# Dividing by the softmax sums after the mixing instead of before it, in a graph attention layer

## The chip, the cores and the metric

One core of a Trainium2 chip. The metric is the device time of one execution in microseconds (us), the median of the timed runs. The kernel handles 16 graphs of 1024 nodes with 512 features and 8 heads, all in float32 accuracy (matmuls take operands that are split into a high and a low part).

## The reference, cut to what matters

```python
q = (inputs @ Wq + bq).reshape(bs, n, 8, 64)        # k and v alike
logits = jnp.einsum('bqhd,bkhd->bhqk', q, k) / np.sqrt(64)
logits = jnp.where((adj > 0)[:, None], logits, -1e9)
attn = jax.nn.softmax(logits, axis=-1)
out = jnp.einsum('bhqk,bkhd->bqhd', attn, v).reshape(bs, n, 512)
out = jax.nn.relu(out @ Wo + bo)
x = _layernorm(x + out)
```

## The kernel before

A first stage, `project` (about 1100 us), makes q, k and v of all graphs and puts them in DRAM. The second, `attend`, is the one in which the change lies. Both are written engine by engine: each engine runs its own list of instructions in order, and semaphores (`until(engine, semaphore, ...)`) join the lists. Nothing is reordered by a planner; what stands ahead on an engine's list runs ahead.

`attend` works in units: one head of one graph is a unit, and a unit has T = 4 steps. A step t holds two tiles of 128 queries by 1024 keys, e = 0 and e = 1. Every engine's list is made of slots, one per step, and within slot t each engine works on a step that is a fixed number ahead or behind:

- PE: `scores(t + 2)` (twelve matmuls into two PSUM tiles `score[0]` and `score[1]`, four banks, one set only), then, in slots 0 and 1 of a unit, half of the mixing of the unit before (`mix`, 16 blocks of keys in CHUNKS = 2 parts), and in slot 3 one output projection (`project_out`, bias and twelve matmuls into `outp`, which is the first bank of `mixed`).
- DVE: `mask_and_max(t + 1, e)` for both tiles (adds the mask, moves the scores to SBUF and takes the row's maximum; this frees the score banks for the next `scores`), then `turn(t, e)` for both (32x32 block transposes into `prob_t`), and in slot 2 the `moments` of a finished output tile.
- ACT: `exponential(t + 1, e)` with the rows' sums, `keep_halves` (two copies of `mixed` to SBUF, in slot 2), `split_high`, `clip`, and `normalise(t + 1)` for the second tile.
- POOL: `invert(t + 1)` (the reciprocal of the sums by a power of -1), `normalise(t + 1)` for the first tile, `add_odd` once per pair of heads, `split_low`, `add_x`, `finish`, and the masks of the next graph.
- SP issues all DMAs in order: `load_qk`, `load_v`, `load_adj`, `load_x`, `store`.

`prob` has a ring of RING = 2 steps for both tiles. The transposed probabilities `prob_t` have two units. The keys that mixing sums over lie in two halves of the PE columns, so `mixed` holds an even and an odd half, which POOL's `add_odd` adds once per pair of heads. Output tile o is projected in slot 39 + 4 (o % 8), counted from the start of its graph, so its work overlaps the next graph's. After the first two graphs a loop of six turns runs two graphs (64 slots) in each; the last two are written out.

Of the kernel before, what the change touches and what calls it, by code (L numbers as in the profile page):

```python
# [4 lines left out]
F32 = mybir.dt.float32  # L5
# [302 lines left out]
def attend(nc, x, adj, wo, bo, qk_all, v_all, out):  # L308
# [14 lines left out]
    CHUNKS = 2  # L323
    CW = PAIRED // CHUNKS
# [37 lines left out]
    with ExitStack() as ctx:  # L362
# [19 lines left out]
        neg_one = sb("neg_one", [P, 2], F32)  # L382
# [38 lines left out]
        normed = [sem("normed_first"), sem("normed_second")]  # L421
# [20 lines left out]

        def att_part(par, h):

            return att[h % 2 * HD:(h % 2 + 1) * HD, par, h // 2, :].rearrange("p (t i r) -> p i t r", t=QT, i=KB)
# [4 lines left out]
        def mixed_part(odd):  # L450
            return mixed[odd * HD:(odd + 1) * HD, :, 0:QT * BLK].rearrange("p i (t r) -> p i t r", t=QT)
# [5 lines left out]
        def _(sp):  # L457
# [13 lines left out]
            def load_v(b, u, quarters):  # L471
                until(sp, part_mixed, b, UNITS * CHUNKS, (u - 1) * CHUNKS)
                sp.nop(nofuse=True)
                for i in quarters:
                    sp.dma_start(v_block[i * BLK:(i + 1) * BLK, u % 2, :, :],
                                 v_all[one(b + u // UNITS), u % HEADS, :, :, :].rearrange("o c j d -> c (o j) d")
                                 ).then_inc(v_in[u % 2], 16)

# [29 lines left out]
            def slot(b, par, t):  # L508
# [18 lines left out]
        def _(pool):  # L527
# [3 lines left out]
            nc.gpsimd.memset(neg_one[:, :], -1.0).then_inc(consts, 1)  # L531

# [11 lines left out]
            def invert(b, t):  # L544
                until(pool, exped, b, TILES, 2 * (t + 1))
                nc.gpsimd.tensor_tensor(row_inv[:, t % RING, :], row_sum[:, t % RING, :], neg_one[:, :], ALU.pow  # L546
                                        ).then_inc(inverted, 1)

            def normalise(b, t):

                until(pool, inverted, b, STEPS, t + 1)
                pool.nop(nofuse=True)
                part = prob[:, t % RING, 0, :]
                nc.gpsimd.tensor_scalar(part, part, row_inv[:, t % RING, 0:1], 1.0, ALU.mult, ALU.mult  # L554
                                        ).then_inc(normed[0], 1)

            def add_odd(b, par, g):

                until(pool, halves_kept, b, 2 * UNITS, 4 * (g + 1))
                part = att[:, par ^ (g // PAIRS & 1), g % PAIRS, :]  # L560
                nc.gpsimd.tensor_tensor(part, part, att_odd[:, :], ALU.add).then_inc(att_kept, 1)  # L561
# [29 lines left out]
            pool.wait_ge(consts, 4)  # L591

            def slot(b, par, t):
                if there(b, t + 1, STEPS):
# [231 lines left out]
```

## Time and profile before

| what | value |
|---|---|
| median of 3 runs | 4086.59 us (4084.77 to 4089.41) |
| the profiled execution's own time | 4092.45 us |
| its span (first to last instruction) | 4090.7 us |
| busy over the span | PE 86%, DVE 70%, ACT 59%, POOL 46% |
| mean granted TensorE clock | 0.911 of full speed |

In the profile, L624 is `scores`, L640 `mix`, L652 and L655 `project_out`, L755 `mask_and_max`, L765 `turn`, L772 and L775 `moments`, L680 `exponential`, L686 and L554 the two `normalise`, L546 `invert`, L561 `add_odd`, L696 and L698 `keep_halves`. The granted clock is given as a share of 2.4 GHz; 0.50 is the other level, 1.2 GHz. In a row of the timeline, what stands in brackets at the end is how long the engine had been idle just before, and who released it.

### The profile page before, as it was taken

What the parts mean: (1) busy time and instruction counts of PE and PEld (TensorE: products, weight loads), DVE (VectorE), ACT (ScalarE), POOL (GpSimd) and SP (SyncE); (2) the same over time, 40 slices, a digit from 0 to 9 for tenths busy, and PEclk for the clock granted to TensorE, in tenths of its full rate; (3) what the DMA queues carried; (4) which work ended last, traced back from release to release, by engine and by line L of the source; (5) the groups of instructions that cost most, each with busy time, mean ns of one, the idle gap of its engine ahead of it and who ended that gap; (6) DMA issues with size and microseconds to landing.
All of it is one profiled execution on the core that took longest, in us unless ns stands there. A gap on an engine that the chain in (4) does not pass through costs nothing.

```text
span 4090.7 us, 115459 instructions
## 1 busy us (share of the span) xinstructions
PE 3519.6 (86%) x45184; PEld 2617.1 (64%) x45184; DVE 2854.2 (70%) x3757; ACT 2411.9 (59%) x3368; POOL 1880.8 (46%) x2104
## 2 busy tenths in 40 slices
PE   8999999999757888888887888888788888888885
PEld 6888888888645556665665666566566656666654
DVE  3333333333278898888888888788788888889991
ACT  2222222222166777776777777677677777777782
POOL 0000000000034666666666666666666666667665
PEclk9999999999878998888888888888888888889898
DMA  6565656565575776766676767676667666777661
GB/s 209 185 192 184 200 175 200 175 200 176 174 160 130 171 174 161 175 163 158 162 173 147 177 161 171 149 176 163 158 164 175 161 161 161 174 167 170 156 142 54
DMA packets 367025, 683.33 MB, mean 167 GB/s; under 512 B 167552, under 2 KB 167552, under 8 KB 333696
## 3 DMA queue, kind: packets, MB, share of 16 engines
q1 hardware_dynamic: 366464, 675.95, 65.0%
q8 instruction: 339, 5.55, 0.6%
q14 instruction: 222, 1.82, 0.2%
HBM read 474.48 MB, written 201.33 MB: 165 GB/s over the span
## 4 chain that ended last, share of the span: by engine, by line
PE 33%; issue 16%; DVE 12%; POOL 9%; ACT 2%; DMA 1%; DVEq 0%; POOLq 0%; SPq 0%; ACTq 0%
PE score L624 14%; PE mixed L640 10%; PE mixed L655 8%; DVE prob L755 5%; DVE prob_t L765 5%; POOL row_inv L546 2%; PE mixed L652 2%; DVE stats L772 1%; POOL prob L554 1%; POOL z L573 1%; ACT prob L680 1%; POOL att L561 1%; POOL att_lo L565 1%; POOL mask L539 1%; DMA prob_t<-in_adj_dram 1%
## 5 line engine op out<-in xcount | busy, mean ns | idle before, releaser
L624 PE MATMUL score<-k_part,q_part 64*128 64x512 f32 x6144 | 997.1, 464 | 511.2 <-DVE neg_max L755 488.9
L755 DVE CUSTOM_DVE_ANT_0 prob<-score,mask 128x1024 f32<-128x1024 f32 x1024 | 1210.8, 1220 | 258.1 <-PE score L624 195.9
L765 DVE STREAM_TRANSPOSE prob_t<-prob 128x1024 f32<-128x1024 f32 x1024 | 1212.7, 1223 | 130.1 <-POOL prob L554 129.9
L680 ACT ACTIVATE prob<-prob,neg_max 128x1024 f32<-128x1024 f32 x1024 | 1165.9, 1139 | 81.2 <-DVE neg_max L755 79.6
L624 PEld LDWEIGHTS score<-k_part,q_part 64*128 64x128 f32 x6144 | 625.1, 214 | 829.0 <-DVE neg_max L755 557.0
L640 PE MATMUL mixed<-prob_t,v_block 32*64 32x256 f32 x32768 | 961.6, 381 | 2.5 <-DVE prob_t L765 2.5
L686 ACT ACTIVATE prob<-prob,row_inv 128x1024 f32<-128x1024 f32 x512 | 590.6, 1154 | 503.0 <-POOL row_inv L546 503.0
L640 PEld LDWEIGHTS mixed<-prob_t,v_block 32*64 32x64 f32 x32768 | 736.5, 133 | 208.1 <-issue 104.7
L546 POOL TENSOR_TENSOR row_inv<-row_sum,neg_one 128x2 f32<-128x2 f32 x512 | 360.4, 704 | 891.7 <-ACT prob L680 891.7
L224 ACT ACTIVATE out_qk<-bank,bias_qk 128x512 fp32r<-128x512 f32 x256 | 176.2, 689 | 807.8 <-PE bank L184 794.7
L554 POOL TENSOR_SCALAR prob<-prob,row_inv 128x1024 f32<-128x1024 f32 x512 | 577.1, 1127 | 90.2 <-POOL row_inv L546 90.2
L528 POOL MEMSET bias_pad<- 128x512 f32 x1 | 0.5, 526 | 1099.6 <-POOLq L54 1099.6
L272 DVE SCALAR_TENSOR_TENSOR out_qk<-bank,bias_qk,out_qk 128x512 fp32r<-128x512 f32 x256 | 191.7, 750 | 428.5 <-ACT out_qk L224 428.3
L184 PE MATMUL bank<-xt_hi,w_hi 128*128 128x512 f32 x1024 | 281.3, 396 | 17.6 <-DVE w_lo L288 17.6
L184 PE MATMUL bank<-xt_lo,w_hi 128*128 128x512 f32 x1024 | 281.3, 396 | 0.0
L184 PE MATMUL bank<-xt_hi,w_lo 128*128 128x512 f32 x1024 | 281.2, 396 | 0.0
L280 DVE TENSOR_TENSOR out_v<-bank,bias_v 128x512 f32<-128x512 f32 x128 | 88.5, 692 | 241.9 <-PE bank L184 237.3
L184 PEld LDWEIGHTS bank<-xt_hi,w_hi 128*128 128x128 f32 x1024 | 192.5, 188 | 64.6 <-issue 17.6
L184 PEld LDWEIGHTS bank<-xt_hi,w_lo 128*128 128x128 f32 x1024 | 192.5, 188 | 47.2
L184 PEld LDWEIGHTS bank<-xt_lo,w_hi 128*128 128x128 f32 x1024 | 192.5, 188 | 47.2
L655 PE MATMUL mixed<-wo_hi,att_hi 128*128 128x512 f32 x512 | 200.8, 530 | 0.0
L680 ACT ACTIVATION_READ_ACCUMULATOR prob<-prob,neg_max 128x1 f32 x1024 | 192.7, 188 | 0.0
(47 smaller groups left out, 3250.9 us busy)
## 6 DMA issues: line engine op xcount, KB each, us to landing
qk_all<-out_qk SPq DMA_DIRECT2D x256, 512.0 KB, 2.8
k_part<-qk_all SPq DMA_DIRECT2D x256, 512.0 KB, 7.9
v_block<-v_all SPq DMA_DIRECT2D x512, 256.0 KB, 6.8
q_part<-qk_all SPq DMA_DIRECT2D x256, 256.0 KB, 6.1
adj_in<-in_adj_dram SPq DMA_DIRECT2D x120, 512.0 KB, 6.8
x_raw<-in_x_t_dram SPq DMA_DIRECT2D x32, 1024.0 KB, 7.2
v_all<-out_v SPq DMA_DIRECT2D x512, 64.0 KB, 1.7
x_res<-in_x_dram SPq DMA_DIRECT2D x128, 256.0 KB, 7.4
```

Source lines behind the costliest of these rows:

```text
L184: last = nc.tensor.matmul(out, lhs, rhs, start=n == 0, stop=n == len(terms) - 1)
L224: nc.scalar.activation(out_qk[:, m % QK_RING, 0, :], bank[n % BANKS][:, :], ACT.Identity, bias=bias_qk[:, which, pair:pair + 1]).then_inc( ...
L272: nc.vector.scalar_tensor_tensor(out=out_qk[:, m % QK_RING, 1, :], in0=bank[n % BANKS][:, :], scalar=bias_qk[:, which, pair:pair + 1], in1 ...
L546: nc.gpsimd.tensor_tensor(row_inv[:, t % RING, :], row_sum[:, t % RING, :], neg_one[:, :], ALU.pow).then_inc(inverted, 1)
L554: nc.gpsimd.tensor_scalar(part, part, row_inv[:, t % RING, 0:1], 1.0, ALU.mult, ALU.mult).then_inc(normed[0], 1)
L624: last = nc.tensor.matmul(score[e][:, cols], q_part[rows, u % 2, a, s * P:(s + 1) * P], k_part[rows, u % 2, c, cols], start=n == 0, stop=n ...
L640: last = nc.tensor.matmul(mixed[cols, i, 0:QT * BLK], v_block[rows, u % 2, 2 * j + odd, :], prob_t[rows, u % 2, 2 * j + odd, :, :, :] .rea ...
L655: last = nc.tensor.matmul(outp, parts[a][:, g, :], w[c][:, g, :], start=False, stop=n == len(terms) - 1)
L680: nc.scalar.activation(part, part, ACT.Exp, bias=neg_max[:, t % RING, e:e + 1], scale=-1.0, accum_out=row_sum[:, t % RING, e:e + 1]).then_ ...
L686: nc.scalar.activation(part, part, ACT.Copy, scale=row_inv[:, t % RING, 1:2]).then_inc(normed[1], 1)
L755: nc.vector.tensor_tensor_reduce(out=prob[:, t % RING, e, :], in0=score[e][:, :], in1=mask[:, par ^ (t // STEPS), t % T + T * e, :], scale ...
L765: nc.vector.transpose(prob_t[:, u % 2, :, e, t % T, :], prob[:, t % RING, e, :].rearrange("p (j c) -> p j c", j=FJ)).then_inc(turned, 1)
```

## The change

The probabilities are no longer normalised. The unnormalised exponentials are transposed and mixed; the reciprocals of the rows' sums multiply the mixed values afterwards. Mixed values have the queries along the free axis, while the sums lie along the partitions, so the reciprocals are brought there in a round trip: POOL takes the power of a unit's eight columns at once, DVE transposes them (32x32 blocks), SP writes the four pieces to `inv_all` in DRAM and reads the row back, broadcast to 64 partitions, into `inv_b`; POOL's `combine` adds the odd half and multiplies by `inv_b`. Around it:

- The first tile's probabilities have one buffer instead of two, the second tile's still two. DVE's slot is now both masks of step t + 1, `turn(t, 1)`, `turn(t + 1, 0)`: the first tile is turned a step earlier. In slot 0 the small transpose `turn_inv` follows.
- Mixing is cut in three parts, of 6, 6 and 4 of the 16 blocks, in slots 0, 1 and 2.
- `keep` has four copies instead of two, in slot 3: the first bank of both halves ahead of the second exponential, the other three banks after it. `project_out` waits for the first two copies only.
- `split_high` and `split_low` come one slot later (one ahead of the projection); `add_odd`, now `combine`, moves from slot 2 to slot 5 of a pair's eight.
- v is loaded two slots later. SP has the stores of the reciprocals in slot 1 and their load in slot 2.

```diff
-    CHUNKS = 2
-    CW = PAIRED // CHUNKS
+    CUTS = (0, 6, 12, 16)
+    CHUNKS = len(CUTS) - 1
+    PIECES = 4
-        prob = sb("prob", [P, RING, 2, N], F32)
+        prob_first = sb("prob_first", [P, N], F32)
+        prob_second = sb("prob_second", [P, RING, N], F32)
-        row_sum = sb("row_sum", [P, RING, 2], F32)
-        row_inv = sb("row_inv", [P, RING, 2], F32)
+        row_sum = sb("row_sum", [P, 2, QT], F32)
+        row_inv = sb("row_inv", [P, BLK], F32)
+        inv_t = sb("inv_t", [P, BLK], F32)
+        inv_b = sb("inv_b", [P, N], F32)
 # SP
+            def store_inv(b, u):
+                until(sp, inv_turned, b, UNITS, u + 1)
+                sp.nop(nofuse=True)
+                until(sp, att_kept, b, PAIRS, u // 2 - PAIRS + 1)
+                sp.nop(nofuse=True)
+                for i in range(KB):
+                    sp.dma_start(inv_row(b, u)[:, :, i, :].rearrange("o c r -> (o c) r"),
+                                 inv_t[i * BLK:i * BLK + QT, :]).then_inc(inv_out, 16)
+            def load_inv(b, u):
+                until(sp, inv_out, b, UNITS * KB * 16, (u + 1) * KB * 16)
+                sp.nop(nofuse=True)
+                until(sp, att_kept, b, PAIRS, u // 2)
+                sp.nop(nofuse=True)
+                sp.dma_start(inv_b[u % 2 * HD:(u % 2 + 1) * HD, :],
+                             inv_row(b, u).rearrange("o c i r -> o (c i r)").to_broadcast([HD, N])).then_inc(inv_in, 16)
-                u, e = (t + 2) // T, (t + 2) % T
+                u, e = t // T, t % T
                 if e < 2 and there(b, u, UNITS) and not (b is FIRST and u < 1):
                     load_v(b, u, (2 * e, 2 * e + 1))
+                u = (t - 5) // T
+                if (t - 5) % T == 0 and there(b, u, UNITS):
+                    store_inv(b, u)
+                u = (t - 6) // T
+                if (t - 6) % T == 0 and there(b, u, UNITS):
+                    load_inv(b, u)
 # POOL
-            def invert(b, t): ...
-            def normalise(b, t): ...
-            def add_odd(b, par, g): ...
+            def invert(b, u):
+                until(pool, exped, b, TILES, 2 * T * (u + 1))
+                until(pool, inv_turned, b, UNITS, u)
+                nc.gpsimd.tensor_tensor(row_inv[:, 0:QT], row_sum[:, u % 2, :], neg_one[:, :], ALU.pow
+                                        ).then_inc(inverted, 1)
+            def combine(b, par, g):
+                part = att[:, par ^ (g // PAIRS & 1), g % PAIRS, :]
+                until(pool, halves_kept, b, PIECES * UNITS, 2 * PIECES * (g + 1))
+                nc.gpsimd.tensor_tensor(part, part, att_odd[:, :], ALU.add).then_inc(odd_added, 1)
+                until(pool, odd_added, b, PAIRS, g + 1)
+                until(pool, inv_in, b, UNITS * 16, (g + 1) * 32)
+                nc.gpsimd.tensor_tensor(part, part, inv_b[:, :], ALU.mult).then_inc(att_kept, 1)
+                if t % T == T - 1 and there(b, t // T, UNITS):
+                    invert(b, t // T)
-                if t % (2 * T) == 2 and there(b, g, PAIRS):
-                    add_odd(b, par, g)
-                for o in outs_of(b, t, -2):
+                if t % (2 * T) == T + 1 and there(b, g, PAIRS):
+                    combine(b, par, g)
+                for o in outs_of(b, t, -1):
                     split_low(b, par, o)
 # PE
-                for j in range(c * CW, (c + 1) * CW):
+                for j in range(CUTS[c], CUTS[c + 1]):
 # ACT (keep, of one half and one range of banks, waits for the whole mixing)
-            def normalise(b, t): ...
+                keeping = t % T == CHUNKS and there(b, u, UNITS)
+                if keeping:
+                    keep(b, par, u, 0, True)
+                    keep(b, par, u, 1, True)
                 for o in outs_of(b, t, 1):
                     clip(b, o)
                 if there(b, t + 1, STEPS):
                     exponential(b, t + 1, 1)
+                if keeping:
+                    keep(b, par, u, 0, False)
+                    keep(b, par, u, 1, False)
-                for o in outs_of(b, t, -2):
+                for o in outs_of(b, t, -1):
                     split_high(b, par, o)
 # DVE
-                until(dve, turned, b, TILES, 2 * (t - RING) + e + 1)
+                until(dve, turned, b, TILES, 2 * (t - RING) + 2 if e else 2 * (t - 1) + 1)
             def turn(b, t, e):
-                until(dve, normed[e], b, STEPS, t + 1)
+                until(dve, exped, b, TILES, 2 * t + e + 1)
+            def turn_inv(b, u):
+                until(dve, inverted, b, UNITS, u + 1)
+                until(dve, inv_out, b, UNITS * KB * 16, u * KB * 16)
+                nc.vector.transpose(inv_t[:, :], row_inv[:, :]).then_inc(inv_turned, 1)
-                for e in range(2):
-                    if t >= 0 and there(b, t, STEPS):
-                        turn(b, t, e)
+                if t >= 0 and there(b, t, STEPS):
+                    turn(b, t, 1)
+                if there(b, t + 1, STEPS):
+                    turn(b, t + 1, 0)
+                u = t // T - 1
+                if t % T == 0 and there(b, u, UNITS):
+                    turn_inv(b, u)
```

## Rows read from the trace of the kernel before

**Rows 1.** Windows: length, busy of PE, PEld, DVE, ACT, POOL, PEclk, DMA share, GB/s.
```profile
2000.00:2500.00 500.00, 420.07 (x6976) 301.92 (x6974) 430.38 (x577) 374.19 (x531) 326.19 (x364) 0.88 0.70 165
```

**Rows 2.** Timeline (start, us): first and last of 119 unit marks; one loop jump.
```profile
1360.19 0.51 PE L652 MATMUL mixed<-bias_pad,ones 128*128 128x512 f32 x1
...
3997.61 0.47 PE L652 MATMUL mixed<-bias_pad,ones 128*128 128x512 f32 x1 [2.31 <-ACT att_odd L698]
...
2215.61 1.23 DVE L755 CUSTOM_DVE_ANT_0 prob<-score,mask 128x1024 f32<-128x1024 f32 x1 [8.86 <-issue]
```

**Rows 3.** Timeline of one unit, PE and DVE.
```profile
2010.83 1.65 PE L624 MATMUL score<-k_part,q_part 64*128 64x512 f32 x12
...
2012.41 3.71 PE L640 MATMUL mixed<-prob_t,v_block 32*64 32x256 f32 x128
...
2016.05 1.65 PE L624 MATMUL score<-k_part,q_part 64*128 64x512 f32 x12
...
2017.95 1.23 DVE L755 CUSTOM_DVE_ANT_0 prob<-score,mask 128x1024 f32<-128x1024 f32 x1 [0.56 <-PE score L624]
...
2020.24 2.37 DVE L765 STREAM_TRANSPOSE prob_t<-prob 128x1024 f32<-128x1024 f32 x2
...
2021.28 1.66 PE L624 MATMUL score<-k_part,q_part 64*128 64x512 f32 x12
...
2022.53 0.65 DVE L772 BATCH_NORM_STATS2 stats<-z 128x6 f32<-128x512 f32 x1
...
2024.03 1.23 DVE L755 CUSTOM_DVE_ANT_0 prob<-score,mask 128x1024 f32<-128x1024 f32 x1 [0.56 <-issue]
...
2026.46 2.93 PE L624 MATMUL score<-k_part,q_part 64*128 64x512 f32 x12 [3.53 <-DVE neg_max L755]
```

**Rows 4.** Waits of the attention stage: total us, times, longest.
```profile
PE score L624 <- DVE neg_max L755: 476.2, 149, 8.1
...
DVE prob L755 <- PE score L624: 195.9, 256, 2.2
...
DVE prob_t L765 <- POOL prob L554: 120.0, 134, 3.4
```

**Rows 5.** Windows: of all engines the first three, of PE alone the last two.
```profile
1425.59:1445.65 20.06, 16.98 (x319) 12.31 (x317) 18.49 (x26) 15.90 (x24) 14.12 (x17) 1.00 0.71 161
...
2029.32:2051.00 21.68, 18.55 (x320) 13.44 (x318) 19.29 (x26) 17.02 (x24) 15.55 (x17) 0.89 0.70 163
...
1240.64:1243.25 2.61, 0.00 (x0) 0.00 (x1) 2.38 (x4) 1.82 (x3) 0.68 (x1) 1.00 0.95 195
...
2044.50:2045.00 0.50, 0.39 (x4) 1.00 1.25 246
...
2046.50:2047.00 0.50, 0.00 (x0) 0.94 0.61 131
```

**Rows 6.** Groups by line in the attention stage: busy us, mean ns | idle before.
```profile
L680 ACT ACTIVATE prob<-prob,neg_max 128x1024 f32<-128x1024 f32 x1016 | 1156.8, 1139 | 78.7 <-DVE neg_max L755 77.1
...
L686 ACT ACTIVATE prob<-prob,row_inv 128x1024 f32<-128x1024 f32 x509 | 587.2, 1154 | 487.4 <-POOL row_inv L546 487.4
L554 POOL TENSOR_SCALAR prob<-prob,row_inv 128x1024 f32<-128x1024 f32 x509 | 572.5, 1125 | 89.6 <-POOL row_inv L546 89.6
L546 POOL TENSOR_TENSOR row_inv<-row_sum,neg_one 128x2 f32<-128x2 f32 x509 | 357.7, 703 | 868.4 <-ACT prob L680 868.4
...
L680 ACT ACTIVATION_READ_ACCUMULATOR prob<-prob,neg_max 128x1 f32 x1016 | 191.2, 188 | 0.0
...
L561 POOL TENSOR_TENSOR att<-att,att_odd 128x1024 f32<-128x1024 f32 x64 | 153.0, 2390 | 7.3 <-ACT att_odd L698 7.3
...
L696 ACT ACTIVATE att<-mixed 64x1024 f32<-64x1024 f32 x128 | 130.8, 1022 | 56.6 <-PE mixed L640 56.3
```

**Rows 7.** Waits of DVE for its own transpose, attention stage: total us, times, longest.
```profile
DVE prob L755 <- DVE prob_t L765: 1.1, 4, 0.3
```

**Rows 8.** DMA issues: KB each, median us from issue to landing.
```profile
v_all<-out_v SPq DMA_DIRECT2D x512, 64.0 KB, 1.7
...
bias_v<-in_L_gnn_bv_dram SPq DMA_DIRECT2D x1, 256.0 KB, 7.6
```

More of the change, by code:

```diff
@@ L305, in _, with attend @@
             batch(ROUNDS - 1, 1, last=True)
-def attend(nc, x, adj, wo, bo, qk_all, v_all, out):
+def attend(nc, x, adj, wo, bo, qk_all, v_all, inv_all, out):
     FIRST, LAST = 0, BATCH - 1
@@ L420, in attend @@
         inverted = sem("inverted")
[L421 removed]
+        inv_turned = sem("inv_turned")
+        inv_out = sem("inv_out")
+        inv_in = sem("inv_in")
+        odd_added = sem("odd_added")
         turned = sem("turned")
@@ L649, in project_out @@
                 until(pe, att_lo_done, b, QT, o + 1)
-                until(pe, halves_kept, b, 2 * UNITS, 2 * (out_slot(o) // T if b is not LAST else min(out_slot(o) // T, UNITS)))
+                u = out_slot(o) // T - 1
+                until(pe, halves_kept, b, PIECES * UNITS, PIECES * u + 2 if there(b, u, UNITS) else PIECES * UNITS)
                 parts, w = (att_hi, att_lo), (wo_hi, wo_lo)
@@ L678, in exponential @@
                 until(act, masked, b, TILES, 2 * t + e + 1)
-                part = prob[:, t % RING, e, :]
-                nc.scalar.activation(part, part, ACT.Exp, bias=neg_max[:, t % RING, e:e + 1], scale=-1.0,
-                                     accum_out=row_sum[:, t % RING, e:e + 1]).then_inc(exped, 1)
-            def normalise(b, t):
-                until(act, inverted, b, STEPS, t + 1)
-                part = prob[:, t % RING, 1, :]
-                nc.scalar.activation(part, part, ACT.Copy, scale=row_inv[:, t % RING, 1:2]).then_inc(normed[1], 1)
@@ new lines, in exponential, with keep @@
+                if t % T == 0 and e == 0:
+                    until(act, inverted, b, UNITS, u - 1)
+                n = t % T + T * e
+                nc.scalar.activation(prob(t, e), prob(t, e), ACT.Exp, bias=neg_max[:, t % RING, e:e + 1], scale=-1.0,
+                                     accum_out=row_sum[:, u % 2, n:n + 1]).then_inc(exped, 1)
+            def keep(b, par, u, odd, first):
+                if odd == 0 and first:
+                    if b is FIRST and u == 0:
+                        act.wait_ge(wo_lo_done, 2)
+                    until(act, part_mixed, b, UNITS * CHUNKS, (u + 1) * CHUNKS)
+                    if u % UNITS == 0:
+                        until(act, att_lo_done, b, QT, (u // UNITS - 1) * QT)
+                if odd == 1 and first and u % 2 == 0:
+                    until(act, odd_added, b, PAIRS, u // 2)
+                i = slice(0, 1) if first else slice(1, KB)
+                to = odd_part(u % HEADS) if odd else att_part(par ^ (u // UNITS & 1), u % HEADS)
+                nc.scalar.activation(to[:, i], mixed_part(odd, i), ACT.Copy).then_inc(halves_kept, 1)
@@ L720, in slot @@
                 u = t // T - 1
-                if t % T == 2 and there(b, u, UNITS):
-                    keep_halves(b, par, u)
+                keeping = t % T == CHUNKS and there(b, u, UNITS)
+                if keeping:
+                    keep(b, par, u, 0, True)
+                    keep(b, par, u, 1, True)
                 for o in outs_of(b, t, 1):
@@ L726, in slot @@
                     exponential(b, t + 1, 1)
-                for o in outs_of(b, t, -2):
+                if keeping:
+                    keep(b, par, u, 0, False)
+                    keep(b, par, u, 1, False)
+                for o in outs_of(b, t, -1):
                     split_high(b, par, o)
-                if there(b, t + 1, STEPS):
-                    normalise(b, t + 1)
             rounds(act, slot)
@@ L798, in build @@
     qk_all = nc.dram_tensor("qk_all", (BATCH, PAIRS, P, 4, N), F32, kind="Internal").ap()
+    inv_all = nc.dram_tensor("inv_all", (HEADS, QT, KB, BLK), F32, kind="Internal").ap()
     v_all = nc.dram_tensor("v_all", (BATCH, HEADS, BLK, FJ, HD), F32, kind="Internal").ap()
     project(nc, xt, wq, bq, wk, bk, wv, bv, qk_all, v_all)
-    attend(nc, x, adj, wo, bo, qk_all, v_all, out)
+    attend(nc, x, adj, wo, bo, qk_all, v_all, inv_all, out)
 _INS = ['x', 'x_t', 'adj', 'L0_gnn_Wq', 'L0_gnn_bq', 'L0_gnn_Wk', 'L0_gnn_bk', 'L0_gnn_Wv', 'L0_gnn_bv',
```

48 lines of the change are left out of this document (14 added, 34 removed).

## The prediction

> **What bounds the kernel now.** I first read the windows by stage. Only the attention stage can change. No engine is full there: in 500 us PE is busy for 420, DVE for 430, ACT for 374, POOL for 326, and the mean granted clock is only 0.88 [rows 1]. Next I took the length of one unit (one head, four steps). Counted from project_out's bias matmul, 118 units lie between 1360.19 and 3997.61 us; in them the loop jumps back six times, each time with a DVE stall as the 8.86 us shown [rows 2]. That makes (2637.4 - 6 x 8.86) / 118 = **21.90 us per unit**.
>
> Then one unit in order of time [rows 3]. PE works without a pause from 2010.83 through scores, half a mix, scores, half a mix, to the scores at 2021.28. These two steps take 10.45 us, 5.22 each: 1.58 of scores (2010.83 to 2012.41) and 3.64 of mix. Then PE stands for 3.53 us, because the next scores need the score banks, and DVE comes to free them only after two transposes, the moments and two masks (2020.24 to 2026.46). So a unit has a stretch in which PE sets the end (5.22 a step against 4.58 of DVE work) and one in which DVE does. Over the stage PE waits 476.2 us for DVE (149 times, 3.2 us each), DVE 195.9 us for PE, and a transpose 120.0 us for POOL's normalise [rows 4].
>
> The third reading matters most. The unit from 1425.59 to 1445.65 ran wholly at a granted clock of 1.00 (2.4 GHz) and took 20.06 us; a usual one (2029.32 to 2051.00) had 0.89 and took 21.68. The fall belongs to the pause: PE did its last work just before 2044.9, and the clock fell to the other level (1.2 GHz) near 2046.9, still in the pause [rows 5]. The scores behind such a pause take 2.93 us instead of 1.65 [rows 3]. **So most of the 1.84 us between 21.90 and 20.06 are the price of the fall, and the pause of the third step causes it.** A normalise of 1.1 us on two engines that aren't full is worth little by itself.
>
> **The change, part by part.** The steps of a unit are called 0 to 3 (t % 4); amounts are per unit.
>
> 1. *Normalise removed.* ACT loses 4 x 1.154, POOL 4 x (1.125 + 0.703) us [rows 6]. Neither bounds. On the path it frees DVE's 120.0 us of waiting, 0.9 per unit; that wait lies just behind the pause, where DVE would also wait for slow scores, so I give it no gain of its own.
>
> 2. *First tile turned one step earlier.* A step of DVE remains two masks and two transposes, 2.29 + 2.29 = 4.58 us (2017.95 to 2022.53) [rows 3]. New: turn(t+1, 0) waits for the exponential of the same step. This starts when the first mask ends (1.2 us) and takes 1.14 + 0.19 [rows 6], so it is over near 2.55 us; DVE comes to the transpose at 2.29 + 1.15 = 3.4. Slack 0.9, nothing paid. The copies and the clip in steps 3 and 0 stand behind the first exponential, so it holds there too; if ACT were later, DVE would wait with the next mask and PE's scores queued behind it.
>
> 3. *One buffer for the first tile.* The next step's mask now waits for the transpose just ahead of it on its own engine. The trace has only four such waits, 1.1 us in all, 0.3 at most [rows 7]. Bounds 0 and 0.38; I take 0.25, near the mean. It shows in two of four steps, since the moments (step 2) and the new small transpose (step 0) stand between in the others: 0.5 us. The Trainium skill (VectorE: DVE Perf Modes, "The DRAIN you can't avoid") says that a semaphore between DVE instructions costs nothing extra; by it these 0.5 us would be 0 and the time some 60 us less. The waits of [rows 7] speak against it.
>
> 4. *The small transpose of the reciprocals* has 1/32 of a large one's columns: between 0.04 and 0.19 (a one-column instruction on ACT), 0.1 taken. It waits for POOL's invert, issued a step earlier, whose power over 8 columns lies between the 0.70 of 2 columns [rows 6] and four times that, 2.8; 1.4 taken. It can start when the unit's last exponential and split_low are through, some 7 us before DVE asks. Hidden.
>
> DVE then needs 4 x 4.58 + 0.94 (moments: 2022.53 to 2024.03 less 0.56 idle) + 0.5 + 0.1 = 19.9, and about 0.1 for that 0.56, which some units have: **20.0** (19.4 to 20.5).
>
> 5. *Mix in three parts* (6, 6, 4 of 16 blocks instead of 8, 8): 7.28 us in all become 2.73, 2.73, 1.82. PE at full clock: 1.58 + 2.73 = 4.3 in steps 0 and 1, 3.4 in step 2, and in step 3 scores and project_out. The full-clock unit has PE busy for 16.98 [rows 5], so project_out takes 16.98 - 4 x 1.58 - 7.28 = 3.4 and step 3 takes 5.0. DVE's steps are 4.6 to 4.9. The loop from mask to scores (2024.03 to 2026.46, 2.43) and on to the mask (2016.05 to 2017.95, 1.90) is 4.33, so PE may be 0.4 late without cost. At full clock PE no longer bounds. **The pause of step 2 becomes 4.58 + 0.94 + 0.1 - 3.4 = 2.2 us.**
>
> 6. *Four copies instead of two* on ACT: by columns they cost the same 2 x 1.02; two more instructions add between nothing and 2 x 1.02; 0.4 taken, by the 0.19 of the one-column instruction [rows 6]. The first two end some 0.6 us before project_out asks for their bank. Hidden; if not, project_out is late by the difference, with 0.4 of slack.
>
> 7. *POOL's combine* makes a second pass of 2.39 us per pair [rows 6], against 2 x 7.3 us freed. Hidden.
>
> 8. *DMAs and SP.* Four stores of 1 KB and one broadcast load of 256 KB. Neither has a row: the nearest are the stores of v, 1.7 us to landing, and bias_v, the same kind of broadcast, 7.6 [rows 8]. Invert, transpose, stores and load make some 14 us from the unit's last exponential; combine asks for the result two to three steps after that, and project_out needs it in time only once a graph. On SP, behind the wait for the small transpose, stand a store of z and the loads of q and k, which wait for later scores anyway; the load of the reciprocals waits for the previous combine, with adj and x queued behind it, needed two steps later. v's loads, two steps later, keep three steps. Hidden; bytes grow by 0.26 on 3.6 MB (165 GB/s x 21.9 us).
>
> 9. *The tail.* A reciprocal, a normalise and a transpose go (0.7 + 1.15 + 1.15), a second pass and two copies' overhead come (2.39 + 0.4): nothing, -5 to +6. The round trip there runs beside 7.3 us of mix and the copies.
>
> **The sum.** It remains whether a pause of 2.2 us still makes the clock fall. Pauses of 3.1 nearly always do. One of 2.61 at 1240.64 did not, the clock stayed at 1.00 through it; but the fall shown came after 2.05 us without work [rows 5]. I take it that half of the units fall. A fall then costs the scores' 1.28 us (2.93 - 1.65) less the slack of 0.4, so 0.85, and little of project_out: 0.9 in all (0.5 to 1.7; today 1.84, without slack). Half of that gives 20.0 + 0.45 = 20.45 per unit, and 128 x (21.90 - 20.45) = 186 us less. The profiled execution has 4092.45 us around its span of 4090.7, 5.9 above the median; against the median, 4086.6 - 186 = **3900 us**.
>
> **The rivals.**
> - *The clock never falls*: 20.0 per unit, 128 x 1.9 = 243 less, 3843 us. For it: the pause of 2.61 us. Against: the fall after 2.05 us. Chance 0.2.
> - *It falls in every unit, or DVE's new waits lie at their upper bounds*: 20.9 to 21.2 per unit, 3960 to 3997. A longer DVE step also lengthens the pause. 0.17.
> - *It doesn't do what it says; the pause stays*, because a late exponential holds DVE beside the copies: only POOL's 120 us go, and 0.6 per unit come (77), about 4040; with 0.4 us more waiting per unit, no change. 0.06.
> - *Slower: the DMA engines become the bound.* Their share is 0.70 [rows 1], 15.3 us of a unit. By bytes the broadcast adds 1.1. But if it held all of them for its whole 7.6 us [rows 8], a unit would need 22.9: +128 us, 4215. It decides from 6.6 us on (21.9 - 15.3). Against it: the other 3.6 MB pass in 15.3 us. 0.07.
>
> **How the numbers follow.** 0.5 for 3900 (its own range 3870 to 3940). The range takes in the first rival and most of the second: 3830 to 3990. A measurement of this kernel can tell about 0.2% (8 us) from no change. Faster: 0.5 + 0.2 + 0.17 + 0.03 = 0.90; same 0.02; slower 0.08 (the last rival and a little of the third).
>
> **What would show it.** The pause before the slow scores near 2.2 us; the granted clock of the stage above 0.92; DVE busy for over 465 of 500 us; DVE's wait for PE at less than half; some 550 us less of ACT and of POOL over the stage. Wrong would be: units of 22 us; DVE waiting for ACT ahead of its transposes; POOL waiting for the reciprocals; PE waiting for q, k or v; a clock still at 0.88 with shorter pauses.

## The result and the profile after

The changed kernel takes **3857.9 us** (median of four runs, 3849.8 to 3863.4) against 4085.7 for the kernel before in the same comparison: ratio 0.944, 95% interval 0.9422 to 0.9458. The forecast was 3900, range 3830 to 3990. The profiled execution took 3858.39 us around a span of 3856.6, which is 234.1 less than before.

The same 500 us window as [rows 1], now of the kernel after (length, busy of PE, PEld, DVE, ACT, POOL, PEclk, DMA share, GB/s):

```profile
2000.00:2500.00 500.00, 433.67 (x7602) 303.10 (x7600) 466.64 (x648) 311.08 (x527) 250.11 (x240) 0.95 0.81 191
```

DVE went from 430 to 467 of 500 us and is now the engine that is nearly full. ACT and POOL fell by 63 and 76. The granted clock went from 0.88 to 0.95. DMA's share is higher, at 0.81, since the same data and the broadcast pass in less time.

The timeline of the kernel after, first and last of the 119 unit marks and one loop jump, against [rows 2] (start, us, engine, line, tile, shape, and in brackets the wait before it):

```profile
1326.68 0.50 PE L689 MATMUL mixed<-bias_pad,ones 128*128 128x512 f32 x1
...
2114.16 1.23 DVE L795 CUSTOM_DVE_ANT_0 prob_first<-score,mask 128x1024 f32<-128x1024 f32 x1 [5.74 <-issue]
...
3765.77 0.47 PE L689 MATMUL mixed<-bias_pad,ones 128*128 128x512 f32 x1 [1.82 <-POOL att_lo L602]
```

From these marks a unit's length follows. I take the mean of all 113 intervals between marks that hold no loop jump, in every kernel below: **21.97 us before, 20.47 after**. Between the marks there are five jumps, not the six that the prediction counts. With five, its own division gives (2637.4 - 5 x 8.9) / 118 = 21.97 instead of 21.90.

The 234 us come from four places:

| place | us less | forecast |
|---|---|---|
| 118 units between the marks, 1.49 each | 176 | 171 (1.45 each) |
| five loop jumps: excess of their units 9.1 before, 4.6 after | 22 | 0 |
| before the first mark (1360.19 against 1326.68) | 33.5 | about 14 (9.5 units) |
| after the last mark (93.1 against 90.8) | 2.3 | about 0 |

One unit of the kernel after, PE and DVE in order of time (against [rows 3]):

```profile
2001.82 1.23 DVE L795 CUSTOM_DVE_ANT_0 prob_first<-score,mask 128x1024 f32<-128x1024 f32 x1
...
2006.61 1.23 DVE L795 CUSTOM_DVE_ANT_0 prob_first<-score,mask 128x1024 f32<-128x1024 f32 x1
...
2011.20 0.17 DVE L813 STREAM_TRANSPOSE inv_t<-row_inv 128x32 f32<-128x32 f32 x1
...
2011.40 1.23 DVE L795 CUSTOM_DVE_ANT_0 prob_first<-score,mask 128x1024 f32<-128x1024 f32 x1
...
2013.84 1.66 PE L660 MATMUL score<-k_part,q_part 64*128 64x512 f32 x12 [0.31 <-DVE neg_max L795]
...
2016.20 1.22 DVE L795 CUSTOM_DVE_ANT_0 prob_first<-score,mask 128x1024 f32<-128x1024 f32 x1
...
2020.22 1.98 PE L676 MATMUL mixed<-prob_t,v_block 32*64 32x256 f32 x64
...
2024.21 2.72 PE L660 MATMUL score<-k_part,q_part 64*128 64x512 f32 x12 [2.02 <-DVE neg_max L795]
...
2027.11 1.23 DVE L795 CUSTOM_DVE_ANT_0 prob_first<-score,mask 128x1024 f32<-128x1024 f32 x1 [0.67 <-PE score L660]
```

From 2001.82 to 2016.20 three steps follow each other every 4.79 us, set by DVE. PE now waits 0.3 us at a step where it used to be the late one. The pause of step 2 is 2.02 us where it was 3.53 in the unit shown before (over all units the median is 2.02 against 3.11). But the scores behind it still take 2.72 us, because the clock had fallen.

Windows around the end of that pause, all engines first, then PE alone (length, busy, PEclk, DMA share, GB/s):

```profile
2022.19:2024.21 2.02, 0.01 (x2) 0.00 (x0) 2.02 (x5) 1.08 (x2) 1.77 (x4) 1.00 0.96 223
```
```profile
2024.00:2024.50 0.50, 0.28 (x2) 0.99 0.89 336
2024.50:2025.00 0.50, 0.50 (x4) 0.50 1.02 393
```

The clock is at 1.00 (2.4 GHz) through the pause and at 0.50 (1.2 GHz) just after PE has started again. Of the pauses of 2.0 to 2.4 us, 46 of 94 were followed by a fall, and of those of 1.5 to 2.0 us, 12 of 24. Before, it was 101 of 106 pauses of 2.8 to 3.2 us.

Waits of the attention stage after (total us, times, longest), against [rows 4] and [rows 7]:

```profile
PE score L660 <- DVE neg_max L795: 353.5, 319, 5.3
DVE prob_first L795 <- PE score L660: 74.2, 120, 1.3
...
DVE inv_t L813 <- POOL row_inv L588: 0.5, 1, 0.5
DVE prob_first L795 <- DVE prob_t L805: 0.2, 1, 0.2
```

PE's waits are more in number but shorter, DVE's wait for PE fell from 195.9 to 74.2, and the wait of the transposes for POOL's normalise (120.0) is gone. The small transpose practically never waits. Nothing on this list is a new wait that costs what was gained.

### The profile page after: what moved, and what is told of

Its sections match the earlier page's. It is cut to its first block, busy times and chain, and to the rows that moved or that the text cites. A ratio compares the mean times of both kernels' runs of the same rounds, so it can differ in the third digit from the quotient of the medians.

```text
span 3856.6 us, 114835 instructions
## 1 busy us (share of the span) xinstructions
PE 3403.1 (88%) x45184; PEld 2496.2 (65%) x45184; DVE 2861.8 (74%) x3885; ACT 1909.8 (50%) x3112; POOL 1318.1 (34%) x1273
## 4 chain that ended last, share of the span: by engine, by line
DVE 32%; issue 21%; PE 16%; DVEq 1%; DMA 1%; ACT 0%; POOL 0%; SPq 0%; POOLq 0%
DVE prob_t L805 15%; DVE prob_second L795 13%; PE score L660 8%; PE mixed L692 5%; PE mixed L676 2%; DVE stats L818 1%; DVE prob_first L795 1%; PE mixed L689 1%; DVE neg_max L795 1%; DVEq L34 1%; DMA prob_t<-in_adj_dram 1%; DVEq L794 0%; DMA k_part<-qk_all 0%; DVE mean_var L821 0%; ACT z L745 0%
## 5 line engine op out<-in xcount | busy, mean ns | idle before, releaser
L660 PE MATMUL score<-k_part,q_part 64*128 64x512 f32 x6144 | 926.0, 437 | 391.2 <-DVE neg_max L795 370.0
L720 ACT ACTIVATE prob_first<-prob_first,neg_max 128x1024 f32<-128x1024 f32 x512 | 588.5, 1150 | 922.6 <-DVE neg_max L795 920.8
L795 DVE CUSTOM_DVE_ANT_0 prob_first<-score,mask 128x1024 f32<-128x1024 f32 x512 | 627.1, 1225 | 145.4 <-PE score L660 78.2
L805 DVE STREAM_TRANSPOSE prob_t<-prob_second 128x1024 f32<-128x1024 f32 x512 | 635.0, 1240 | 0.0
L795 DVE CUSTOM_DVE_ANT_0 prob_second<-score,mask 128x1024 f32<-128x1024 f32 x512 | 624.6, 1220 | 0.0
L805 DVE STREAM_TRANSPOSE prob_t<-prob_first 128x1024 f32<-128x1024 f32 x512 | 615.9, 1203 | 0.0
L720 ACT ACTIVATE prob_second<-prob_second,neg_max 128x1024 f32<-128x1024 f32 x512 | 587.2, 1147 | 1.6
L610 POOL TENSOR_TENSOR z<-z,x_res 128x512 f32<-128x512 f32 x128 | 164.8, 1287 | 665.2 <-ACT z L745 660.7
L602 POOL TENSOR_TENSOR att_lo<-att,att_hi 128x512 fp32r<-128x512 f32 x128 | 163.5, 1278 | 530.9 <-ACT att_hi L740 530.9
L588 POOL TENSOR_TENSOR row_inv<-row_sum,neg_one 128x8 f32<-128x8 f32 x128 | 210.8, 1647 | 68.6 <-ACT prob_second L720 68.6
```

Of the source, the lines that this page charges most:

```text
L588: nc.gpsimd.tensor_tensor(row_inv[:, 0:QT], row_sum[:, u % 2, :], neg_one[:, :], ALU.pow).then_inc(inverted, 1)
L602: nc.gpsimd.tensor_tensor(att_lo[:, :, :], att_tile(par, o), att_hi[:, :, :].bitcast(F32), ALU.subtract).then_inc(att_lo_done, 1)
L610: nc.gpsimd.tensor_tensor(zo, zo, x_res[:, o % 2, :], ALU.add).then_inc(summed, 1)
L660: last = nc.tensor.matmul(score[e][:, cols], q_part[rows, u % 2, a, s * P:(s + 1) * P], k_part[rows, u % 2, c, cols], start=n == 0, stop=n ...
L720: nc.scalar.activation(prob(t, e), prob(t, e), ACT.Exp, bias=neg_max[:, t % RING, e:e + 1], scale=-1.0, accum_out=row_sum[:, u % 2, n:n + ...
L795: nc.vector.tensor_tensor_reduce(out=prob(t, e), in0=score[e][:, :], in1=mask[:, par ^ (t // STEPS), t % T + T * e, :], scale=-SCALE / SHR ...
```

## The experiments

All times are medians with three rounds; ratios are to the kernel before on the same chip, with the 95% interval.

**The two parts of the change, each alone.** The first experiment keeps the division behind the mix and goes back to two halves. (The four copies follow the cut and come one step earlier.)

```diff
-    CUTS = (0, 6, 12, 16)
+    CUTS = (0, 8, 16)
```

> The whole change, but with the mixing in two halves as before (and the copies one step earlier, where the mixing ends). Theory (the clock): PE has only the scores in step 2, the pause there grows to about 4 us (4.58 + 0.94 + 0.1 - 1.6), steps 0 and 1 are set by PE again (5.22), the clock falls in nearly every unit: 21.3 to 22 us per unit, 3980 to 4080 us, granted clock of the stage 0.88 to 0.90. Rival (what was gained is the normalise taken off ACT and POOL and the waits for it): stays within 30 us of the changed kernel, 3830 to 3890 us.

Measured: 4000.0 us, ratio 0.978 [0.976, 0.979], 21.40 us per unit, and a granted clock of 0.91 in the window shown further down, where 0.88 to 0.90 were expected. The second is the kernel before, with its normalise, and the mix in three parts.

```diff
-    CHUNKS = 2
-    CW = PAIRED // CHUNKS
+    CUTS = (0, 6, 12, 16)
+    CHUNKS = len(CUTS) - 1
...
-                for j in range(c * CW, (c + 1) * CW):
+                for j in range(CUTS[c], CUTS[c + 1]):
...
-                if t % T == 2 and there(b, u, UNITS):
-                    keep_halves(b, par, u)
+                keeping = t % T == CHUNKS and there(b, u, UNITS)
+                if keeping:
+                    keep(b, par, u, 0, True)
+                    keep(b, par, u, 1, True)
...
-                for o in outs_of(b, t, -2):
+                for o in outs_of(b, t, -1):
```

> The kernel before with the mixing in three parts alone (with the four copies, the later split, the later add of the odd half and the later loads of v that belong to it); the normalise stays where it was. Theory (the clock): the pause of step 2 shrinks to 2.2 to 2.6 us, so fewer falls; DVE still waits for POOL's normalise behind slow scores: 20.5 to 21.2 us per unit, 3880 to 3980 us. Rival (the normalise is what counts): 4060 to 4100 us, no change beyond 0.5%.

Measured: 3979.8 us, 0.973 [0.971, 0.975], 21.26 per unit. So each part alone gains: 0.57 us per unit without the normalise, 0.71 with three parts. Together they gain 1.50, more than the sum. Both times lie where the theory of the pause and its falls had them, the second at its upper edge (its unit is 0.06 beyond), and far from the rivals.

But the second doesn't bear out the theory's reason. Its pauses are longer than expected, 2.8 us in the median and not 2.2 to 2.6, and still fewer of them are followed by a fall: 20 of the 48 pauses of 2.8 to 3.2 us, where before it was 101 of 106 of the same length. So the length of a pause alone doesn't decide whether the clock falls; what else does, no run here tests. And neither experiment says yet what the gain is made of.

**Taking the clock's price away.** If falls of the clock are what the pause costs, then filling it with matmuls whose result is thrown away should give the price back. After, with twelve such matmuls in step 2:

```diff
+                if c == 2 and there(b, u, UNITS):
+                    if b is FIRST and u == 0:
+                        pe.wait_ge(wo_lo_done, 2)
+                    for n in range(12):
+                        fill = nc.tensor.matmul(mixed[:, 1, QT * BLK:HALF], ones[:, :], bias_pad[:, 0:QT * BLK],
+                                                start=True, stop=True)
+                    fill.then_inc(pause_filled, 1)
...
+                    until(act, pause_filled, b, UNITS, u + 1)
```

> The changed kernel, with 12 matmuls of 128x128 by 256 behind the third part of the mixing (their result goes to columns of PSUM that nobody reads), some 1.4 us in the pause of step 2. Theory (the clock): what is left of the pause is 0.6 us, the granted clock stays at 1.00, every unit takes the 19.8 us of those without a fall: 3858 - 128 x 0.6 = 3780 us (3765 to 3805). Rival (the falls are a companion of something else, such as DMA or DVE waits, and cost nothing by themselves): the clock rises, the time stays at 3858, or grows where the matmuls delay the next scores.

Measured: 3818.9 us, 0.934 [0.932, 0.936], 19.97 per unit: faster than after, but 14 us above the stretch expected. Its window, and its timeline around one pause:

```profile
2000.00:2500.00 500.00, 463.43 (x8036) 332.65 (x8028) 472.93 (x657) 314.94 (x533) 254.63 (x243) 0.99 0.80 193
```
```profile
1998.88 1.23 DVE L804 CUSTOM_DVE_ANT_0 prob_first<-score,mask 128x1024 f32<-128x1024 f32 x1
...
2003.67 1.23 DVE L804 CUSTOM_DVE_ANT_0 prob_first<-score,mask 128x1024 f32<-128x1024 f32 x1
...
2009.60 1.69 PE L710 MATMUL mixed<-bias_pad,ones 128*128 128x256 f32 x12
...
2011.69 1.66 PE L661 MATMUL score<-k_part,q_part 64*128 64x512 f32 x12 [0.40 <-DVE neg_max L804]
```

The filler takes 1.69 us, PE then waits 0.40, and the scores take 1.66 instead of 2.72. The clock is at 0.99, and a unit takes 20.47 - 19.97 = 0.50 less. DVE, at 473 of 500, is the bound, with the same steps of 4.79.

The 118 units between the marks give 60 us, but the profiled executions differ by only 43: each of the five loop jumps now costs 7.3 us over a common unit instead of 4.6, and the stretch after the last mark is 3 us longer. The filler itself costs a unit nothing that can be seen: of the units of after, 13 had a clock of 1.00 from end to end, and without the very last, which is cut short at 15.98 us, their mean is 20.07.

**The same in the kernel before.** Its pause is longer, so it takes 22 such matmuls. To make room for them, the copies and project_out's sources were moved as in the second experiment.

```diff
+                    for n in range(22):
+                        fill = nc.tensor.matmul(mixed[:, 1, QT * BLK:HALF], ones[:, :], bias_pad[:, 0:QT * BLK],
+                                                start=True, stop=True)
```

> The kernel before, normalise and two halves of mixing kept, with 22 such matmuls in the pause of step 2 (some 2.6 us of 3.1) and the copies in step 3 so that they wait for them. Theory (the clock): granted clock 1.00, units of 20.1 to 20.4 us as the one unit of before that ran at full clock: 3860 to 3900 us, so that filling a pause alone gives nearly the whole gain of the change. Rival (the normalise, or the balance of PE's steps): 4060 us and more, as PE has more to do.

Measured: 3959.4 us, 0.968 [0.966, 0.969], 20.95 per unit. **Neither theory holds.** The clock is worth 21.97 - 20.95 = 1.02 us of a unit of before, not the 1.9 that the first theory needs. That leaves 20.95 - 19.97 = 0.98 us that have nothing to do with the clock. The window, one stretch of the timeline and the longest wait of DVE show where they are:

```profile
2000.00:2500.00 500.00, 465.10 (x7824) 351.19 (x7823) 450.50 (x604) 400.73 (x606) 343.26 (x383) 0.99 0.72 174
```
```profile
2010.59 1.15 ACT L696 ACTIVATE prob<-prob,row_inv 128x1024 f32<-128x1024 f32 x1 [0.81 <-POOL row_inv L548]
2010.73 1.12 POOL L556 TENSOR_SCALAR prob<-prob,row_inv 128x1024 f32<-128x1024 f32 x1 [0.18 <-POOL row_inv L548]
...
2011.89 2.37 DVE L782 STREAM_TRANSPOSE prob_t<-prob 128x1024 f32<-128x1024 f32 x2 [0.87 <-POOL prob L556]
```
```profile
DVE prob_t L782 <- POOL prob L556: 136.5, 209, 1.1
```

At full clock the transposes still stand behind mask, exponential, reciprocal and normalise. They wait 209 times, 136.5 us in all, which is 1.07 per unit. This suggests that the wait of [rows 4], 120.0 us, was on the path and not hidden behind the pause; what it is worth, only kernels without it can tell.

**A new theory, and the table that tests it.** The new theory, formed from the fourth experiment: at full clock the normalise costs 1.0 us per unit, and PE's balance, so the number of parts, adds at most 0.4 once it is gone; the rest is the clock. Two more kernels complete a table at full clock, both with the filler: the second experiment with 12 matmuls, and the first with 18 and its copies back in step 3.

```diff
-                keeping = t % T == CHUNKS and there(b, u, UNITS)
+                keeping = t % T == 3 and there(b, u, UNITS)
```

> The kernel before with the mixing in three parts and 12 matmuls in what is left of the pause, normalise kept. After the filled kernel of before kept units of 20.95 us at full clock, the new theory is that the normalise itself costs 1.0 us per unit, because the transposes wait for POOL at the end of the chain mask, exponential, reciprocal, normalise; PE's balance does not matter at full clock. It expects 20.7 to 21.0 us per unit, 3920 to 3960 us. Rival (the two long steps of PE, 5.22 us, are what is left): 20.0 us per unit, 3820 to 3850 us.

Measured: 3932.8 us, 0.961 [0.960, 0.963], 20.97 per unit, as the new theory has it. (It is 27 us faster than the fourth all the same. That lies outside the units: the five loop jumps cost 6.5 us each over a common unit against 9.1, and the first mark comes 11 us earlier.) Its transposes wait still longer for POOL:

```profile
DVE prob_t L782 <- POOL prob L556: 163.3, 220, 1.1
```

> The changed kernel with the mixing in two halves (copies in step 3) and 18 matmuls in the longer pause, so no normalise and full clock. New theory (the normalise's wait is the 1.0 us): 20.0 to 20.4 us per unit, as PE's two steps of 5.22 us beside DVE's 4.79 cost at most 0.4 net of slack: 3820 to 3880 us. Rival (PE's balance): 20.9 us per unit, 3950 us.

Measured: 3889.1 us, 0.951 [0.949, 0.952], 20.46 per unit: 9 us and 0.06 per unit above what the new theory expected, and 0.44 below the rival. It lies halfway between 19.97 and 20.95, so with two halves neither the normalise nor PE's balance is the whole. Part of it may belong to neither. In this kernel PE stands 28 times, 31.4 us in all, for nothing that the profile shows ("issue"); in the third experiment it is four times and 2.3 us:

```profile
PE mixed L677 <- issue: 18.4, 17, 3.1
PE score L661 <- issue: 13.0, 11, 2.1
```

The longest falls inside a mix. Their cause is open. If all of it was on the path, a unit without them would be some 0.27 us shorter.

The windows of two more kernels without filler and with it, at the same place, show that the clock is what the filler changes. Without it, two halves and no normalise, then normalise and three parts:

```profile
2000.00:2500.00 500.00, 425.71 (x7225) 305.54 (x7231) 446.56 (x618) 296.88 (x503) 236.41 (x229) 0.91 0.77 183
```
```profile
2000.00:2500.00 500.00, 423.16 (x7285) 296.63 (x7283) 441.26 (x593) 393.16 (x593) 338.04 (x378) 0.93 0.70 169
```

and the same two with it:

```profile
2000.00:2500.00 500.00, 464.33 (x7890) 346.31 (x7894) 460.51 (x638) 308.95 (x523) 245.03 (x237) 0.98 0.79 189
```
```profile
2000.00:2500.00 500.00, 441.18 (x7635) 319.10 (x7639) 446.62 (x603) 398.58 (x602) 344.73 (x385) 0.99 0.70 172
```

Us per unit, without filler / with it, and the difference as the price of the falls:

| | two halves | three parts |
|---|---|---|
| normalise on the path | 21.97 / 20.95, 1.02 | 21.26 / 20.97, 0.29 |
| none | 21.40 / 20.46, 0.94 | 20.47 / 19.97, 0.50 |

Read by columns at full clock, the normalise is worth 0.49 with halves and 1.00 with three parts. Read by rows, three parts are worth nothing with the normalise and 0.50 without it. So at full clock a unit of before loses 0.98 in all, and the two parts of the change give it back only together. With the normalise, three parts gain by the clock alone, as far as units go. Three limits of this table. With two halves and no normalise, the 0.27 of unexplained stalls could raise 0.49 to 0.76 and lower 0.50 to 0.23. With two halves the filled kernels also have their copies elsewhere than the unfilled ones, so 1.02 and 0.94 may hold a little of that. And "none" differs from "normalise" by all that the change brings with it, the earlier turn of the first tile and its single buffer too; no run here takes out the normalise by itself.

**The round trip through DRAM.** A second broadcast of 256 KB per unit, into a spare place in DRAM, and combine waiting for both:

```diff
+                sp.dma_start(inv_spare[u % HEADS, :, :],
+                             inv_row(b, u).rearrange("o c i r -> o (c i r)").to_broadcast([HD, N])).then_inc(inv_in, 16)
...
-                until(pool, inv_in, b, UNITS * 16, (g + 1) * 32)
+                until(pool, inv_in, b, UNITS * 32, (g + 1) * 64)
```

> The changed kernel with a second transfer of 256 KB per unit beside the broadcast of the reciprocals (the same rows, to a spare place in DRAM that nobody reads; combine waits for both). Theory (the DMA engines do not bound): no change beyond 8 us, 3850 to 3866 us. Rival (the engines are near their bound, share 0.81): some of the 1.1 us per unit shows, 3880 us or more.

Measured: 3856.7 us, 0.942 [0.940, 0.944]: no difference from after. And with neither store nor load:

```diff
-                    store_inv(b, u)
+                    pass
...
-                    load_inv(b, u)
+                    pass
```

> The changed kernel without the trip of the reciprocals through DRAM: no stores and no load, combine multiplies by ones (so the rows are left undivided; reciprocal and small transpose remain). Theory (the trip is hidden behind other work): no change beyond 8 us in the middle of the run, at most 10 us less in all from the last graph's end. Rival (it holds POOL or SP somewhere): 3820 us or less.

Measured: 3849.2 us, 0.941 [0.939, 0.942], 20.40 per unit against 20.47. That is 7.5 us or 0.2% below the kernel with two broadcasts, which ran beside it, and the intervals of the two overlap: what the trip costs can't be told from nothing. The DMA issues of the kernel after, with one broadcast, then those of the kernel with two (KB each, median us to landing), and the window of the latter:

```profile
inv_b<-inv_all SPq DMA_DIRECT2D x128, 256.0 KB, 6.6
```
```profile
inv_b<-inv_all SPq DMA_DIRECT2D x128, 256.0 KB, 5.6
...
inv_spare<-inv_all SPq DMA_DIRECT2D x128, 256.0 KB, 5.8
```
```profile
2000.00:2500.00 500.00, 432.44 (x7663) 302.62 (x7648) 470.14 (x653) 314.03 (x531) 249.70 (x240) 0.96 0.82 205
```

Each of the two lands no later than the one does, and the share of the DMA engines rises from 0.81 to 0.82 only. The rival that the DMA engines become the bound is ruled out.

**The wait for the own transpose.** Here the three buffers that the tiles have in all are handed out in turn, so that a mask needn't wait for the transpose just ahead of it:

```diff
-        prob_first = sb("prob_first", [P, N], F32)
-        prob_second = sb("prob_second", [P, RING, N], F32)
+        prob_ring = sb("prob_ring", [P, 3, N], F32)
...
-                until(dve, turned, b, TILES, 2 * (t - RING) + 2 if e else 2 * (t - 1) + 1)
+                until(dve, turned, b, TILES, since(par, t, e) + 1)
```

> The changed kernel with the same three buffers of probabilities handed out in turn, so that a mask never waits for the transpose just ahead of it (two steps in 64 excepted). The trace of the changed kernel shows steps of 4.79 us where 4.58 were back to back. Theory (the wait costs 0.2 in two steps): 0.4 us less per unit, 3800 to 3815 us, if the clock falls as often as now; if the shorter unit brings more falls, between 3815 and 3850. Rival (the wait costs nothing, the pipeline has to drain anyway): 3858 us, and steps of 4.79.

Measured: 3853.8 us, 0.942 [0.940, 0.944]: nothing gained. The time is the rival's, but not for the rival's reason, as the clock shows. Its mean over the span is 0.939 to 0.944 in the four runs, against 0.959 to 0.962, and in the profiled execution, which took 11 us longer than the median, 2.59 us of a unit pass at the lower level against 1.67. Shorter DVE steps leave the pause at 2.02 us in the median, as in the kernel after, and 92 of 122 pauses are followed by a fall, against 62 of 122. Whether that is the whole reason only the same with the filler can tell:

> Both: three buffers in turn and the 12 matmuls in the pause, so that the clock is out of it. Theory: steps of 4.58 throughout, 19.55 us per unit: 3819 - 128 x 0.4 = 3767 us (3755 to 3785). Rival (the wait costs nothing): 3819 us.

Measured: **3752.5 us**, 0.918 [0.916, 0.919], 19.45 per unit, 2.5 us below the range expected: the fastest of all, faster than both kernels. Its window, three of its masks and the transposes ahead of the first:

```profile
2000.00:2500.00 500.00, 473.61 (x8159) 341.26 (x8165) 477.21 (x671) 321.98 (x546) 256.12 (x248) 0.99 0.83 199
```
```profile
2008.46 2.37 DVE L838 STREAM_TRANSPOSE prob_t<-prob_ring 128x1024 f32<-128x1024 f32 x2
2010.75 1.19 DVE L828 CUSTOM_DVE_ANT_0 prob_ring<-score,mask 128x1024 f32<-128x1024 f32 x1
...
2015.39 1.18 DVE L828 CUSTOM_DVE_ANT_0 prob_ring<-score,mask 128x1024 f32<-128x1024 f32 x1
...
2019.94 1.19 DVE L828 CUSTOM_DVE_ANT_0 prob_ring<-score,mask 128x1024 f32<-128x1024 f32 x1
```

Steps of 4.64 and 4.55 us instead of 4.79. At full clock the own wait is worth 19.97 - 19.45 = 0.52 us per unit, 66 us of the whole. Without the filler the falls took nearly all of it back: their price went from 0.50 to 20.41 - 19.45 = 0.96 (0.87 if the slow profiled execution is set to the median).

## Why the prediction was right, and where it wasn't

The direction was right, and the size to 42 of 228 us; so was most of the sum for the kernel after. What the gain was made of was wrong.

**The reading of before: wrong.** The prediction says that "most of the 1.84 us between 21.90 and 20.06 are the price of the fall", and of the normalise, in part 1, "I give it no gain of its own". With the clock held up, the kernel before still takes 20.95. The clock was worth 1.02 us, about half. The other half, 0.98, is the normalise together with the spread of PE's work. How it divides depends on which goes first: taken out with two halves, the normalise gives 0.49 and the three parts then 0.50; with three parts made first, they give nothing and the normalise then 1.00.

The step that failed is the use of the unit of 20.06 us [rows 5] as the length of one without a fall. Its first mark stands just behind a fall, and the slow scores had set it back. Its last mark stands behind fast ones:

```profile
1422.73 2.93 PE L624 MATMUL score<-k_part,q_part 64*128 64x512 f32 x12 [2.91 <-DVE neg_max L755]
1425.59 0.55 PE L652 MATMUL mixed<-bias_pad,ones 128*128 128x512 f32 x1
...
1444.05 1.67 PE L624 MATMUL score<-k_part,q_part 64*128 64x512 f32 x12 [3.08 <-DVE neg_max L755]
1445.65 0.50 PE L652 MATMUL mixed<-bias_pad,ones 128*128 128x512 f32 x1
```

So the window is short by what the fall had cost the unit ahead of it. (The clock of 1.00 that its row gives is rounded; its first 0.13 us still ran at the lower level.) The same trace has four units that ran at the upper level from mark to mark; they take 20.65 to 21.05 us, 20.90 in the mean, which is what the filled kernel takes. The argument that the 120.0 us of [rows 4] lie "just behind the pause" was not tested against such a unit either.

This didn't spoil the result, because the time of after was built from its own instructions and not by taking gains off the old unit:

| step of the prediction | forecast | measured |
|---|---|---|
| 2. first tile turned earlier, no new wait for ACT | 0 | none among DVE's waits |
| 3. own wait, per affected step | 0.25, two steps | 4.79 - 4.58 = 0.21, two steps and the one with the small transpose |
| 4. small transpose | 0.1 (0.04 to 0.19) | 0.17 |
| 4. power over 8 columns | 1.4 (0.7 to 2.8) | 1.65, hidden |
| DVE-bound unit at full clock | 20.0 | 19.97 (with filler) |
| 5. pause of step 2 | 2.2 | 2.02 (median and unit shown) |
| 6. four copies, more than two | 0.4 | 0.34, hidden |
| 8. broadcast, to landing | 7.6 as nearest row | 6.6, hidden |
| falls | half of the units, 0.45 | about half, 0.50 |
| unit after | 20.45 | 20.47 |

That half of the units fall was taken between a pause that fell and one that didn't, and not derived; that it came true is luck, and so is the 0.02 us between 20.45 and 20.47.

The costs of the new operations stand in these groups of the kernel after (busy, mean ns, idle before):

```profile
L588 POOL TENSOR_TENSOR row_inv<-row_sum,neg_one 128x8 f32<-128x8 f32 x127 | 209.2, 1647 | 68.6 <-ACT prob_second L720 68.6
...
L813 DVE STREAM_TRANSPOSE inv_t<-row_inv 128x32 f32<-128x32 f32 x128 | 21.8, 170 | 0.5 <-POOL row_inv L588 0.5
```

**Step 3, the own wait.** The prediction weighed the rule of the Trainium skill (VectorE: DVE Perf Modes, "The DRAIN you can't avoid") that a semaphore between DVE instructions costs nothing extra, which the page states from a chain of eight copies. Here it does cost: the mask that waits for the transpose just ahead starts 0.21 us later than it could, and handing out the buffers in turn, at full clock, saves 66 us. In the kernel after, such a mask starts 0.13 us after the transpose has ended, which is too short to be listed among the waits:

```profile
2005.28 1.20 DVE L805 STREAM_TRANSPOSE prob_t<-prob_first 128x1024 f32<-128x1024 f32 x1
2006.61 1.23 DVE L795 CUSTOM_DVE_ANT_0 prob_first<-score,mask 128x1024 f32<-128x1024 f32 x1
```

With three buffers it starts 0.08 us before the transposes ahead of it have ended (2008.46 + 2.37 against 2010.75). In the times of the kernel after and of the one with three buffers alone this can't be seen, since the falls hide it. The step with the small transpose takes 4.79 like the others: the prediction had 4.58 + 0.1 for it and no wait. For the three steps together it had 0.6 us over 3 x 4.58, and 0.63 was measured.

**What the forecast left out: 42 us (3900 - 3858).** The profiled executions differ by 234 us, 48 more than the 186 forecast; the medians by 6 less, as the profiled execution of before was slow by that much. Of the 48, some 5 us are the units between the marks (21.97 and 20.47 where I had 21.90 and 20.45). The 21.90 is low by the sixth jump that isn't there. Some 20 us are the units ahead of the first mark, which have no moments and no project_out yet: they fell from about 22.9 to about 19.7 us, where I gave them the common 1.45. And 22 us are the loop jumps: DVE's stall there went from 8.7 to 9.1 down to 4.1 to 5.7 us. The tail gave 2.3. The cause of the stall stays open. Over all traces it was 5.5 to 9.6 us with the normalise and 3.8 to 7.0 without it, so the ranges overlap; and what a jump costs over a common unit also grew when only the filler came (4.6 to 7.3 us after). No run was made to test it.

**The rivals.** "The clock never falls" is what the filler brings about: 3819, where I had 3843. "It falls in every unit" is nearest in the kernel with three buffers (92 of 122 pauses), though its shorter steps pay for it. That a late exponential holds DVE: no such wait among DVE's. That the DMA engines become the bound: ruled out by the second broadcast, which cost nothing that can be measured.

## What to carry to other kernels

The price of a stall is best read by removing the stall: filler work that holds the clock up separates what the clock costs from what a dependency costs. Whoever reads it from a unit that happens to lack the stall must see that the stall before hasn't moved the unit's first mark: 20.06 us here, against 20.90 in units with an undisturbed mark. A forecast built from the new kernel's own instructions can survive a wrong account of the old one, as it did here. And when a step gets shorter but the pause stays, ask what the clock will do: here an edit worth 66 us at full clock showed nothing until the pause was filled.

## What the hardware showed that I had not expected

- Throwaway matmuls in a pause pay: 3857.9 to 3818.9 us after, and a ratio of 0.968 (3959.4 us) before, there with the copies moved.
- Shortening DVE's steps made the granted clock worse, from 0.959-0.962 to 0.939-0.944 over the span, with pauses of the same 2.0 us.
- In the kernel after, a pause of 2.0 to 2.4 us was followed by a fall as often as not (46 of 94), with three buffers 64 of 87 times. The fall came near the pause's end or just after it (the median 0.28 us after), so that the work behind it pays. Of pauses of 2.8 to 3.2 us, 101 of 106 were followed by a fall before and 20 of 48 in the second experiment.
- A wait of DVE for its own previous instruction costs 0.21 us here (steps of 4.79 against 4.58).
- A second 256 KB broadcast from a 4 KB source cost nothing that can be measured (3856.7 against 3857.9), at a DMA share that rose from 0.81 to 0.82.
